# Two graph layers on eight cores: the inverse roots of the last layer norm taken block by block as a power on GpSimd, with epsilon as a 65th column of the squares

### Which function is being tuned?

```python
h = maximum(layernorm(x), 0)                       # (h - mu) / sqrt(var + 1e-5)
u = par_u[0] * par_u[1] * (diag_u[:, None] * h[:2048] @ W_u) + h[:2048]
i = par_i[0] * par_i[1] * (diag_i[:, None] * h[2048:] @ W_i) + h[2048:]
e = concatenate([u, i])
h2 = adj @ (adj.T @ e)                             # adj is 5120 x 5120, float32
out = (h2 - mean(h2)) * rsqrt(var(h2) + 1e-5) * ln_gamma + ln_beta + h
x1 = x + out
```

### Which lines change?

The sum of squares of each block reads 65 columns instead of 64: VectorE writes the square root of D times epsilon into the 65th column of the block's PSUM bank beforehand, so that the sum is D times (variance plus epsilon). GpSimd raises each block's sum to the power -0.5 with one 128x1 instruction for each block, and gamma is multiplied by the square root of D early in the kernel. VectorE, which multiplied all five blocks by gamma, then made the inverse roots of all five at once from a square root of ScalarE with a Newton step and a reciprocal, and then scaled the five blocks, now multiplies a block by gamma and scales the one before it. The five banks of `h2` are others (`H2_BANKS`), and the matmuls that fold the first six panels into them wait for the 65th columns. Buffers behind `own_squares` move, since it is wider.

```diff
-        self.squares = m.new("own_squares", [P, PART, D])
+        self.squares = m.new("own_squares", [P, PART, D + 1])
...
-    H2_BANKS = (0, 1, 2, 6, 7)
+    H2_BANKS = (2, 4, 6, 7, 0)
...
@@ gpsimd_stream
-        link(nc.gpsimd.memset(o.eps[:], LN_EPS))
+        link(nc.gpsimd.memset(o.less_half[:], -0.5))
...
+        for b in range(OB):
+
+            pool.wait_ge(h2_squared, b + 1)
+            nc.gpsimd.tensor_tensor(o.h2_inv[:, b:b + 1], o.h2_ssq[:, b:b + 1], o.less_half[:], ALU.pow).then_inc(h2_inv, 1)
@@ scalar_stream
+        act.wait_ge(eps_set, OB)
         for b in range(OB):
 
             act.wait_ge(h2_done, b + 1)
-            nc.scalar.activation(o.squares[:, b, :], k.bank(H2_BANKS[b], D), ACT.Square, accum_out=o.h2_ssq[:, b:b + 1])\
+            nc.scalar.activation(o.squares[:, b, :], k.bank(H2_BANKS[b], D + 1), ACT.Square, accum_out=o.h2_ssq[:, b:b + 1])\
               .then_inc(h2_squared, 1)
-        act.wait_ge(h2_squared, OB)
-        nc.scalar.activation(o.h2_sd[:], o.h2_ssq[:], ACT.Sqrt, bias=o.eps[:], scale=1.0 / D).then_inc(h2_root, 1)
@@ vector_stream
+            link(nc.vector.tensor_scalar(o.gamma, o.gamma, math.sqrt(D), None, ALU.mult))
...
+        def set_eps(b):
+
+            nc.vector.memset(k.bank(H2_BANKS[b], 1, D), math.sqrt(D * LN_EPS)).then_inc(eps_set, 1)
...
-        ssq, sd, inv, tmp = o.h2_ssq, o.h2_sd, o.h2_inv, o.tmp[:, 0:OB]
+        dve.wait_ge(own_copied, groups_before(len(PANELS)))
+        for b in range(OB - 1):
+            set_eps(b)
 
         dve.wait_ge(rows_done, LAST)
         nc.vector.tensor_copy(o.h2_t[:, ROW_COLS:OWN], k.bank(ROW_BANKS[1], ROW_COLS)).then_inc(h2_out, 1)
+        dve.wait_ge(h2_out, 2)
+        set_eps(OB - 1)
         read_edge(dve, LAST)
+        def scale(b):
+
+            dve.wait_ge(h2_inv, b + 1)
+            nc.vector.scalar_tensor_tensor(o.rest[:, b, :], o.centred[:, b, :], o.h2_inv[:, b:b + 1], o.rest[:, b, :],
+                                           ALU.mult, ALU.add).then_inc(x1_ready, 1)
+
         for b in range(OB):
 
             dve.wait_ge(h2_squared, b + 1)
-            if b == OB - 1:
-                link(nc.vector.tensor_scalar(tmp, ssq[:], 1.0 / D, LN_EPS, ALU.mult, ALU.add))
-                link(nc.vector.reciprocal(inv[:], tmp))
             link(nc.vector.tensor_tensor(o.centred[:, b, :], k.bank(H2_BANKS[b], D), o.gamma, ALU.mult))
-
-        dve.wait_ge(h2_root, 1)
-        link(nc.vector.tensor_tensor(inv[:], sd[:], inv[:], ALU.mult))
-        link(nc.vector.scalar_tensor_tensor(tmp, inv[:], -0.5, sd[:], ALU.mult, ALU.mult))
-        link(nc.vector.scalar_tensor_tensor(inv[:], tmp, 1.5, inv[:], ALU.add, ALU.mult))
-        for b in range(OB):
-            nc.vector.scalar_tensor_tensor(o.rest[:, b, :], o.centred[:, b, :], inv[:, b:b + 1], o.rest[:, b, :],
-                                           ALU.mult, ALU.add).then_inc(x1_ready, 1)
+            if b > 0:
+                scale(b - 1)
+        scale(OB - 1)
@@ fold_rows
         for b in range(OB):
+            pe.wait_ge(eps_set, b + 1)
             nc.tensor.matmul(k.bank(H2_BANKS[b], D), o.h2_t[:, b * P:(b + 1) * P], o.fold[:],
                              start=True, stop=True, skip_group_check=True)
```

More of the change, by code:

```diff
@@ L1619, in __init__ @@
         self.centre2 = m.new("own_centre2", [P, 2, D])
-        self.eps = m.new("own_eps", [P, 1])
         self.small = m.new("own_small", [P, SMALL])
@@ L1627, in __init__ @@
         self.mean, self.var, self.root, self.tmp = (m.new(f"own_{n}", [P, NB]) for n in ("mean", "var", "root", "tmp"))
-        self.h2_ssq, self.h2_sd, self.h2_inv = (m.new(f"own_h2_{n}", [P, OB]) for n in ("ssq", "sd", "inv"))
+        self.less_half = m.new("own_less_half", [P, 1])
+        self.h2_ssq, self.h2_inv = (m.new(f"own_h2_{n}", [P, OB]) for n in ("ssq", "inv"))
         self.greatest, self.top = m.new("own_greatest", [P, LATE + 1]), m.new("own_top", [P, 1])
@@ L1649, in own_rows @@
     top_ready, top_turned, top_read = k.sem("own_top_ready"), k.sem("own_top_turned"), k.sem("own_top_read")
-    h2_out, h2_done, h2_squared, h2_root = k.sem("own_h2_out"), k.sem("own_h2_done"), k.sem("own_h2_squared"), k.sem("own_h2_root")
-    x1_ready = k.sem("own_x1_ready")
+    h2_out, h2_done, h2_squared, h2_inv = k.sem("own_h2_out"), k.sem("own_h2_done"), k.sem("own_h2_squared"), k.sem("own_h2_inv")
+    x1_ready, eps_set = k.sem("own_x1_ready"), k.sem("own_eps_set")
     PANEL_BANK = (2, 3, 2, 3, 2, 4, 3)
@@ L1799, in norm @@
             link(nc.vector.tensor_tensor(o.centred[:], x, mean.unsqueeze(2).to_broadcast(shape), ALU.subtract))
-            link(nc.vector.tensor_tensor(o.squares[:], o.centred[:], o.centred[:], ALU.mult))
-            link(nc.vector.reduce_sum(var, o.squares[:], AX.X))
+            link(nc.vector.tensor_tensor(o.squares[:, :, 0:D], o.centred[:], o.centred[:], ALU.mult))
+            link(nc.vector.reduce_sum(var, o.squares[:, :, 0:D], AX.X))
             nc.vector.tensor_scalar(var, var, 1.0 / D, LN_EPS, ALU.mult, ALU.add).then_inc(var_ready, 1)
```

### What does the profiler show before the change?

The page is one execution under the profiler, slowest core; times in us unless marked ns, Lnnn a source line. Parts: engine busy times, 40 slices in busy tenths (PEclk is TensorE's granted clock), DMA queues, the critical chain, the costliest instruction groups (busy, mean ns, idle before and its releaser), DMA issues.

```text
span 334.9 us, 3362 instructions; the slowest of 8 cores (331.6 to 334.9 us)
## 1 busy us (share of the span) xinstructions
PE 273.2 (82%) x1431; PEld 127.4 (38%) x1431; DVE 74.5 (22%) x149; ACT 43.4 (13%) x99; POOL 2.5 (1%) x15
## 2 busy tenths in 40 slices
PE   0579899998999778689979756999785999999783
PEld 0436444353533222163322213433221445547552
DVE  4631776717015000000700000033000006010003
ACT  1204211101600000051000003400000322000002
POOL 2000000000000000000000000000000000000000
PEclk9999999997999979779997998999799999999998
DMA  7999999999999999999999999999999999998950
GB/s 197 319 350 338 328 333 338 335 339 325 342 342 330 347 352 338 333 313 357 335 330 337 355 335 333 349 335 340 347 340 334 338 346 340 343 311 256 287 179 23
DMA packets 9810, 106.74 MB, mean 319 GB/s; under 512 B 1088, under 2 KB 2368, under 8 KB 4544
## 3 DMA queue, kind: packets, MB, share of 16 engines
q1 hardware_dynamic: 9792, 106.49, 94.9%
HBM read 106.32 MB, written 0.16 MB: 318 GB/s over the span
## 4 chain that ended last, share of the span: by engine, by line
DMA 57%; PE 33%; DVE 4%; ACT 3%; issue 1%; SPq 0%; DVEq 0%; ACTq 0%
DMA own_ring<-slab 55%; PE ps L1926 24%; PE ps L1913 4%; PE ps L1903 3%; DMA own_x<-x_turned 3%; ACT own_turned L1731 2%; DVE own_emb L1818 1%; DVE own_h L1816 1%; PE ps L2006 1%; ACT own_wide L1739 0%; PE ps L1894 0%; PE ps L1940 0%; DVE own_rest L1885 0%; ACT own_h_t L1752 0%; PE ps L1943 0%
## 5 line engine op out<-in xcount | busy, mean ns | idle before, releaser
L1926 PE MATMUL ps<-own_ring,own_emb 128*64 128x512 f32 (+1 forms) x880 | 196.1, 583 | 33.8 <-DMA own_ring<-slab 28.3
L1926 PEld LDWEIGHTS ps<-own_ring,own_emb 128*64 128x64 f32 x880 | 66.3, 141 | 142.8 <-issue 91.7
L1913 PE MATMUL ps<-own_ident,own_ring 128*128 128x128 f32 x200 | 33.8, 319 | 20.8 <-DMA own_ring<-slab 14.5
L1786 DVE COPY own_edge<-ps 128x512 f32<-128x512 f32 (+2 forms) x7 | 3.8, 540 | 202.2 <-PE ps L1940 173.1
L1913 PEld LDWEIGHTS ps<-own_ident,own_ring 128*128 128x128 f32 x200 | 25.2, 160 | 32.8 <-issue 12.4
L1731 ACT ACTIVATE own_turned<-ps 128x512 f32<-128x512 f32 (+1 forms) x55 | 28.7, 557 | 27.6 <-PE ps L1913 27.4
L1739 ACT ACTIVATE own_wide<-ps 128x512 f32<-128x512 f32 (+1 forms) x7 | 3.8, 537 | 205.6 <-PE ps L1926 205.6
L1838 DVE TENSOR_REDUCE own_greatest<-own_turned 128x1 f32<-128x5120 f32 x5 | 27.4, 5479 | 5.4 <-ACT own_turned L1731 5.4
L1954 PE MATMUL ps<-own_turned,own_edge 128*64 128x320 f32 x152 | 26.5, 434 | 0.0
L1954 PEld LDWEIGHTS ps<-own_turned,own_edge 128*64 128x64 f32 x152 | 12.8, 137 | 12.6 <-issue 8.4
L1903 PEld LDWEIGHTS ps<-own_small,own_h_t 64*128 64x128 f32 x80 | 10.5, 205 | 6.8 <-issue 6.8
(11 more groups left out here) (52 smaller groups left out, 47.4 us busy)
## 6 DMA issues: line engine op xcount, KB each, us to landing
own_ring<-slab SPq DMA_DIRECT2D x31, 2560.0 KB, 31.2
own_ring<-slab SPq DMA_DIRECT2D x8, 1280.0 KB, 31.0
own_ring<-slab SPq DMA_DIRECT2D x15, 640.0 KB, 7.8
own_ring<-slab SPq DMA_DIRECT2D x1, 1536.0 KB, 12.4
own_x<-x_turned SPq DMA_DIRECT2D x8, 160.0 KB, 22.7
own_ring<-slab SPq DMA_DIRECT2D x1, 1024.0 KB, 7.8
own_ring<-slab SPq DMA_DIRECT2D x1, 384.0 KB, 5.4
own_ring<-slab SPq DMA_DIRECT2D x1, 256.0 KB, 3.9
```

The lines of the kernel that those rows point to most:

```text
L1913: done = nc.tensor.transpose(k.bank(TURN_BANKS[n % 2], P, m * P), tile(u)[:, at, c:c + P], o.ident[:])
L1926: done = nc.tensor.matmul(k.bank(PANEL_BANK[panel], cols, rows=slice(D * half, D * half + D)), o.emb[:, b, :], tile(u)[:, at, q * cols:(q ...
```

### What were the times without the change?

| what | value |
|---|---|
| median of 3 runs | 336.34 us (336.29 to 338.42) |
| profiled execution, own time | 336.71 us |
| its span on the slowest core (core 2) | 334.9 us |
| spans of all cores | 331.6 to 334.9 us |
| TensorE (PE) busy | 273.2 us, 82% of the span |
| VectorE (DVE) busy | 74.5 us, 22% |
| ScalarE (ACT) busy | 43.4 us, 13% |
| GpSimd (POOL) busy | 2.5 us, 1%, 15 instructions |
| DMA, mean rate | 319 GB/s over the span |
| chain that ended last | 57% DMA, 33% PE, 4% DVE, 3% ACT |

### What did the forecast say?

Matrix loads were taken to bound the kernel almost to its end; shortening the tail from 2.47 to 0.76 us would gain 1.7 us, about 1.5 with slower powers, giving 334.8 us, range 333.7 to 336.4.

### Faster or slower?

New time over old: 1.0055, so slower.

The changed kernel is slower. Its median is 338.74 us (338.06 to 340.28, 16 runs), against 336.98 us for the kernel before, run beside it (336.11 to 338.42, 16 runs); the ratio is 1.0055 with a 95% interval from 1.0039 to 1.0071, and the medians lie 1.76 us apart. The profiled execution took 338.56 us, and the slowest core's span is 336.7 us (core 3).

A forecast was written before the change was run, and what follows sets the result against it.

The forecast's parts named there:

- within 1% of the one before: Outcome class for the whole run's time: chance 0.89, against 0.04 for faster and 0.07 for slower by over 1%.
- all that is shortened between the last sum of squares and the store: Tail after the last load, taken as one chain: any shortening there shortens the run equally; 2.47 us before.
- From the last sum to the store: Tail after the change: gamma product 0.22 us, two scalings about 0.21 us each, gaps some 0.12 us; 0.76 us.
- A power alone: One GpSimd power in the tail, with hand-overs: 0.3 to 0.6 us, estimated from small GpSimd operations of 0.10 to 0.26 us.
- A scaling by itself: VectorE's scaling of one block in the tail, blocks 3 and 4 after the last sum: about 0.21 us each.
- the 1.7 forecast: Gain in us from the shorter tail; about 1.5 us if a power takes some tenths longer.
- The 65th columns and the wait of the folding matmuls: Before the folding matmuls at 319.20 us: five tiny VectorE fills, with the new wait over in time.
- a slow power of 1.5 us: Strongest way to the slower side: five powers in a row from 328.05 us, ending 3.5 us later, about 340 us.

### Why was the prediction wrong?

The forecast was 334.8 us against 336.34 before, a gain of 0.5% (range 333.7 to 336.4). The kernel took 338.74 us, a loss of 0.55% against the 336.98 us measured beside it. That the time stayed within 1% of the one before, as was thought likeliest, is luck: a gain in the tail and a larger loss behind it partly cancelled, and the loss was not foreseen.

**The main cause.** GpSimd leaves the changed kernel late. The exit, from the issue of the store to the end of the span, takes 5.47 us (median of the cores) instead of 2.60 us, 2.87 us more. In it GpSimd needs 3.75 us instead of 0.55 us from the conditional branch over the second layer to its drain, and the other engines wait for it in the last barrier. The reading is that GpSimd's code behind that branch comes only when the branch is taken. Before, it came early, as an 8 KB instruction packet at 8 to 10 us, behind a branch of GpSimd's at 4.1 us that existed only because it carried the last wait of GpSimd's set-up. The new powers took over that wait, and the branch was gone. With that one wait taken out of the kernel before, nothing else touched and GpSimd idle, the kernel lost 1.3% (ratio 1.0133, interval 1.0083 to 1.0183). With one early branch put back into the whole changed kernel, it was 0.4% faster than the kernel before (0.9962, interval 0.9938 to 0.9987). That the branch decides is shown by these runs; that what it brings is the far code is inferred from the packets. The Trainium skill, in "Runtime: NRT & Kernel Launch", section "Instruction fetch mechanics", says that a taken branch whose target isn't in the engine's window of fetched pages forces a transfer of that page before execution can continue. The conditional branch of the changed kernel fits this with its 2.8 to 4.4 us, though the instruction packets that start just behind it have ended 0.6 to 2.4 us before GpSimd's drain. That an earlier branch can bring the far code in rests on these runs alone.

**The step that failed.** The forecast said that all that is shortened between the last sum of squares and the store shortens the run by as much. It treated the stretch behind the store as fixed. That holds only while every engine leaves as it did before. The change moved GpSimd's last wait of the set-up from the branch at the end of its block to the first power, the branch vanished with it, and the stretch grew from 2.60 to 5.47 us. That GpSimd now works late is not the reason: with GpSimd idle from 4.1 us on and that wait taken out, the stretch was 5.71 us. The sign that something stood there was in the page before: the last row of work was the store at 332.33 us, and the span went on to 334.9 us. The forecast did not ask what those 2.6 us were made of.

**A term that was mis-sized.** From the last sum to the store the forecast had 0.76 us, if the last power was ready 0.45 us after its sum. Measured were 1.41 us: 0.51 us until the last power starts, 0.55 us for it, 0.03 us to VectorE, 0.28 us for the last scaling and 0.04 us to the store. The five powers follow each other every 0.52 us, while the blocks' sums come every 0.43 us, so they form a queue: the first starts 0.15 us after its sum, the last 0.51 us. This queue was not reckoned, and it is 0.36 us of the miss. A power alone was put at 0.3 to 0.6 us with its hand-overs; the instruction took 0.55 us, and the first one was ready 0.72 us after its sum, so that estimate was a little low too. A scaling by itself took 0.28 us and not 0.21. With the powers left out the same stretch took 0.85 us, near the forecast's sum. The gain in the tail was 1.08 us of the 1.7 forecast.

**What was right.** The 65th columns and the wait of the folding matmuls cost nothing that shows: the fills end at 317.6 us and the matmuls start at 319.5 us. The tail did shorten. The way to the slower side that was named, a slow power of 1.5 us, did not happen, and with five small fills on GpSimd added to the kernel before, no power in it, the loss was there all the same (ratio 1.0100, interval 1.0056 to 1.0145).

### What carries over to other kernels?

When an idle engine is given work near the end, look at how it leaves the kernel: compare, for each engine, the time from its last branch to its drain, and the instruction packets, in both traces. A stretch of the span behind the last row of work is not fixed, and the view of waits may name the wrong engine for a barrier, so read the drains one by one. A wait that looks useless may be what keeps a branch alive. Here the missing branch made the exit 2.9 to 3.1 us longer, about 0.9% of the run, and putting it back turned a loss of 0.55% into a gain of 0.4%.

### What did the runs show of the hardware?

- GpSimd took 2.80 to 4.41 us from the far conditional branch to its drain in the four kernels that have neither the early nor the late extra branch (32 cores), against 0.54 to 0.56 us in the three kernels with a branch at 4.1 us (24 cores).
- An 8 KB instruction packet followed GpSimd's branch to the next instruction on every core: 4 to 7 us behind it when it came at 4.1 us, with the matrix streaming, and 1.1 us behind it when it came at 330.5 to 335.8 us, with all loads of the matrix done. From the late branch to the drain behind the far target it took 2.7 to 3.1 us.
- Instruction packets are 8 KB on one queue and 16 KB on the other here. The Trainium skill, "Runtime: NRT & Kernel Launch", section "Instruction fetch mechanics", gives 16 KiB blocks for all engines and a prefetch that is purely sequential. The 8 KB packets differ from the first; so does the early packet from the second, if it is the far code, which GpSimd reached some 320 us later. The measurement decides.
- A 128x1 power on GpSimd took 0.55 us, five of them in a row 2.63 us.
